# Self-attention with split half-precision products: the second row product and its maximum placed earlier, and the output normalisation shared out differently among ScalarE, GpSimd and VectorE

## The edit

In a head, TensorE issues the second row product straight after key tile 1, where it stood after key tile 2, and VectorE takes its maximum before `product_rest`, where it stood after. The normalisation of the outputs is rearranged. Before, the projected rows went to z, the aggregation of all four tiles' statistics came in head 10, ScalarE scaled and shifted z (heads 13, 14), and GpSimd multiplied by gamma and added into X (heads 14, 15). After, the projected rows stay in y; VectorE aggregates and negates the mean tile by tile right after its statistics (heads 3, 5, 7, 9); ScalarE writes z = y - mean (heads 4, 6, 8, 10); GpSimd multiplies by gamma (heads 8, 12); VectorE multiplies by 1/deviation and adds into X in one instruction per tile, two tiles at the end of head 13 and two at the end of head 0 of the next batch.

```diff
--- before.py
+++ after.py
@@ -241,7 +241,7 @@
         ln_x = LayerNorm(core, ctx, "a_lnx", 1e-5, NT - TT)
         x_shift = sb("x_shift", [P, NT - TT])
         ln_y = LayerNorm(core, ctx, "a_lny", 1e-6)
-        less_mean, y_shift = sb("less_mean", [P, TT]), sb("y_shift", [P, TT])
+        less_mean = sb("less_mean", [P, TT])
         xn = sb("xn", [P, TT, D])
         xnT = sb("xnT", [P, 2, DC, S], F16)
         y_base, y, z = sb("y_base", [P, TT, D]), sb("y", [P, TT, D]), sb("z", [P, TT, D])
@@ -285,7 +285,7 @@
         av_full, av_taken = sem("av_full"), sem("av_taken")
         y_based, beta_added = sem("y_based"), sem("beta_added")
         x_normed, xn_free, y_seeded, y_rooted = sem("x_normed"), sem("xn_free"), sem("y_seeded"), sem("y_rooted")
-        y_normed, z_added = sem("y_normed"), sem("z_added")
+        y_means, y_centred, z_made = sem("y_means"), sem("y_centred"), sem("z_made")
 
         ROW, ST, AV, JOB = 0, 2, 5, 6
         PARTS = ((0, 0), (0, 1), (1, 0))
@@ -513,12 +513,12 @@
                         if ahead:
                             product(("qk", b, h), h % 2, (c + 2) % HC, bank_of["qk", h])
                         key_tile(b, h, 1)
+                        if more or c + 1 < HC:
+                            rows((c + 1) % HC, 2 * (h % 2) + 1, pair_no(b, h, 1))
                         if h == TURN_ROWS and more:
                             pe.wait_ge(xn_rows, b + 2)
                             turn_rows(b, 0, bank_of["rows", 0])
                         key_tile(b, h, 2)
-                        if more or c + 1 < HC:
-                            rows((c + 1) % HC, 2 * (h % 2) + 1, pair_no(b, h, 1))
                         if h in TURN and h != TURN_ROWS and (h > 1 or finish):
                             turn_heads(b, h, TURN[h], bank_of["turn", h])
                         key_tile(b, h, 3)
@@ -611,15 +611,13 @@
                     if TT - 1 in tiles:
                         last.then_inc(xn_rows, 1)
 
-                def normalise_outputs(half):
-
-                    if half == 0:
-                        act.wait_ge(y_rooted, 1)
-                        act.sem_inc(y_rooted, -1)
-                    for t in (2 * half, 2 * half + 1):
-                        last = nc.scalar.activation(z[:, t, :], z[:, t, :], ACT.Identity, scale=ln_y.rstd[:, t:t + 1],
-                                                    bias=y_shift[:, t:t + 1])
-                    last.then_inc(y_normed, 1)
+                def centre(t):
+
+                    act.wait_ge(y_means, 1)
+                    act.sem_inc(y_means, -1)
+                    centred = nc.scalar.activation(z[:, t, :], y[:, t, :], ACT.Identity, bias=less_mean[:, t:t + 1])
+                    if t % 2:
+                        centred.then_inc(y_centred, 1)
 
                 def batch(b, finish, more):
                     for h in range(H):
@@ -640,8 +638,8 @@
                         if h in TURN and h != TURN_ROWS and (h > 1 or finish):
                             heads_out(TURN[h], bank_of["turn", h])
                         powers(h, 3)
-                        if finish and h in (13, 14):
-                            normalise_outputs(h - 13)
+                        if finish and h - 2 in PROJ_B:
+                            centre(PROJ_B[h - 2])
                         if h == TURN_ROWS:
                             heads_out(TURN[h], bank_of["turn", h])
                         if b == 0 and h == 8:
@@ -732,12 +730,12 @@
                     if half == 0 and t == 0:
                         dve.wait_ge(y_based, 1)
                         dve.sem_inc(y_based, -1)
-                    nc.vector.tensor_tensor((y, z)[half][:, t, :], ps[:, JOB + bank, 0:D], (y_base, y)[half][:, t, :],
+                    nc.vector.tensor_tensor(y[:, t, :], ps[:, JOB + bank, 0:D], (y_base, y)[half][:, t, :],
                                             ALU.add).then_inc(projected, 1)
 
                 def centre(t):
 
-                    nc.vector.scalar_tensor_tensor(out=z[:, t, :], in0=z[:, t, :], scalar=ln_y.mean_var[:, t, 0:1], in1=gam[:],
+                    nc.vector.scalar_tensor_tensor(out=z[:, t, :], in0=y[:, t, :], scalar=ln_y.mean_var[:, t, 0:1], in1=gam[:],
                                                    op0=ALU.subtract, op1=ALU.mult)
 
                 def add_to_rows(b, tiles):
@@ -756,10 +754,6 @@
                         before = (h - 1) % H
                         projected = before in (PROJ_A, PROJ_B)[before in PROJ_B] and (finish or h - 1 in PROJ_A and h > 1)
                         new_values = before in VALUES and (finish if h == 0 else more or h - 1 < NEXT)
-
-                        if b >= 2 and h == 3:
-                            dve.wait_ge(z_added, 2)
-                            dve.sem_inc(z_added, -2)
 
                         def projection():
                             half = 1 if before in PROJ_B else 0
@@ -774,16 +768,12 @@
                         if new_values:
                             values_rest(*VALUES[before], bank_of["v", VALUES[before]])
                         if finish and h == 10:
-                            for t in range(TT):
-                                nc.vector.bn_aggr(ln_y.mean_var[:, t, :], ln_y.stats[:, t, :])
-                            dve.drain()
-                            nc.vector.tensor_scalar(less_mean[:], ln_y.mean_var[:, :, 0], -1.0, None, ALU.mult)
                             rsqrt_seed(nc, dve, ln_y)
                             dve.drain().then_inc(y_seeded, 1)
+                        if more or c + 1 < HC:
+                            row_max((c + 1) % HC, 2 * (h % 2) + 1)
                         if more or h < NEXT:
                             product_rest(h % 2, (c + 2) % HC, bank_of["qk", h])
-                        if more or c + 1 < HC:
-                            row_max((c + 1) % HC, 2 * (h % 2) + 1)
                         if h == TURN_ROWS and more:
                             rows_rest(0, bank_of["rows", 0])
                         rest(b, h)
@@ -807,9 +797,22 @@
                         if finish and before in PROJ_B:
                             t = PROJ_B[before]
                             dve.drain()
-                            nc.vector.bn_stats(ln_y.stats[:, t, :], z[:, t, :])
-                            if t == TT - 1:
-                                dve.drain()
+                            nc.vector.bn_stats(ln_y.stats[:, t, :], y[:, t, :])
+                            dve.drain()
+                            nc.vector.bn_aggr(ln_y.mean_var[:, t, :], ln_y.stats[:, t, :])
+                            dve.drain()
+                            nc.vector.tensor_scalar(less_mean[:, t:t + 1], ln_y.mean_var[:, t, 0:1], -1.0, None, ALU.mult)
+                            dve.drain().then_inc(y_means, 1)
+                        if finish and h == 13:
+                            dve.wait_ge(z_made, 2)
+                            dve.sem_inc(z_made, -2)
+                        if finish and h == 13:
+                            dve.wait_ge(y_rooted, 1)
+                            dve.sem_inc(y_rooted, -1)
+                        if finish and h == 13:
+                            add_to_rows(b - 1, (0, 1))
+                        if b >= 2 and h == 0:
+                            add_to_rows(b - 2, (2, 3))
 
                 nc.vector.memset(v_hi[:, :, :, HD:HD + 1], 1.0)
                 nc.vector.memset(qd[:], 0.0)
@@ -866,14 +869,13 @@
                 for b in range(1, B - 1):
                     batch(b, finish=True, more=True)
                 batch(B - 1, finish=True, more=False)
-                dve.wait_ge(z_added, 2)
-                dve.sem_inc(z_added, -2)
+                add_to_rows(B - 2, (2, 3))
                 divide(H - 1)
                 add_projection(0, PROJ_A[0], bank_of["proj", 0])
                 for h, t in PROJ_B.items():
                     add_projection(1, t, (h // 2) % 2)
                 dve.drain()
-                ln_y.statistics(dve, lambda t: z[:, t, :])
+                ln_y.statistics(dve, lambda t: y[:, t, :])
                 ln_y.inverse_root(dve)
                 for t in range(TT):
                     centre(t)
@@ -901,7 +903,7 @@
                 def add_beta(b, half):
                     seq = X[:, b * TT:(b + 1) * TT, :][:, halves[half], :]
                     nc.gpsimd.tensor_tensor(seq, seq, each(bet), ALU.add)
-                    if half and b == B - 1:
+                    if half:
                         pool.drain().then_inc(beta_added, 1)
 
                 def diagonals(c, part, no):
@@ -925,14 +927,12 @@
                     nc.gpsimd.tensor_tensor(p_lo[:, h % 2, 2:KT, :], probs[:, h % 2, 2:KT, :], p_hi[:, h % 2, 2:KT, :],
                                             ALU.subtract).then_inc(p_made_pool, 1)
 
-                def add_outputs(b, half):
-
-                    pool.wait_ge(y_normed, 1)
-                    pool.sem_inc(y_normed, -1)
```

(14 more changed lines are left out.)

## What the kernel has to compute

```python
def _L0_attn_ref(x, w_q, w_k, w_v, w_proj, b_proj, ln_gamma, ln_beta):
    q = split_heads(x @ w_q)
    k = split_heads(x @ w_k)
    v = split_heads(x @ w_v)
    attn = jnp.einsum('bnqd,bnkd->bnqk', q, k) * HEAD_DIM ** (-0.5)
    attn = jax.nn.softmax(attn, axis=-1)
    o = jnp.einsum('bnqk,bnkd->bnqd', attn, v)
    o = o.transpose(0, 2, 1, 3).reshape(x.shape[0], x.shape[1], NUM_HEADS * HEAD_DIM)
    y = o @ w_proj + b_proj + x
    mean, var = jnp.mean(y, -1, keepdims=True), jnp.var(y, -1, keepdims=True)
    return (y - mean) * jax.lax.rsqrt(var + EPS) * ln_gamma + ln_beta

x = x + _L0_attn_ref(_layernorm(x), ...)
x = x + _L0_xattn_ref(_layernorm(x), ctx_1024, ctx_1024, ...)
x = x + _L0_ffn_ref(_layernorm(x), ...)
...
```

## Where the time went without the edit

| | before |
|---|---|
| median of three runs | 2021.91 us |
| the profiled execution's own time | 2020.81 us |
| its span in the profile | 2019.1 us |
| TensorE (PE) busy over the span | 1640.5 us, 81% |
| VectorE (DVE) busy | 1427.3 us, 71% |
| ScalarE (ACT) busy | 1237.3 us, 61% |
| GpSimd (POOL) busy | 897.2 us, 44% |
| mean granted clock of TensorE | 0.896 |

### One profiled run, no edit

The page is one execution under the profiler, slowest core; times in us unless marked ns, Lnnn a source line. Parts: engine busy times, 40 slices in busy tenths (PEclk is TensorE's granted clock), DMA queues, the critical chain, the costliest instruction groups (busy, mean ns, idle before and its releaser), DMA issues. The chain is left out here.

```text
span 2019.1 us, 39904 instructions
## 1 busy us (share of the span) xinstructions
PE 1640.5 (81%) x13396; PEld 1068.5 (53%) x13396; DVE 1427.3 (71%) x3033; ACT 1237.3 (61%) x2330; POOL 897.2 (44%) x884
## 2 busy tenths in 40 slices
PE   3889999999999999999579997223554699896777
PEld 1456666666666666666357775122332466665433
DVE  6977777777777777777444678686782777876765
ACT  2767777777777777777334585544784444444745
POOL 0656676676766666676400000037443456552000
PEclk9999999999999999999867899555776799996799
DMA  6223232323222222323121221245013202221002
GB/s 211 59 58 71 58 72 59 68 62 71 60 66 65 66 64 60 69 59 72 30 90 65 77 97 55 95 153 190 11 43 91 87 26 38 36 27 22 1 12 72
DMA packets 171121, 135.65 MB, mean 67 GB/s; under 512 B 82259, under 2 KB 153782, under 8 KB 170678
## 3 DMA queue, kind: packets, MB, share of 16 engines
q1 hardware_dynamic: 165558, 118.59, 22.2%
q0 software_dynamic: 5376, 14.69, 3.7%
HBM read 61.92 MB, written 12.58 MB: 37 GB/s over the span
## 5 line engine op out<-in xcount | busy, mean ns | idle before, releaser
L710 DVE TENSOR_REDUCE a_top<-ps 128x2 f32<-128x1024 f32 x256 | 312.3, 1220 | 156.7 <-DVEq L709 156.4
L914 POOL TENSOR_TENSOR a_ops<-a_ident_down,a_top 64x256 f16<-64x256 f32 x256 | 259.9, 1015 | 322.5 <-DVE a_top L710 313.5
L598 ACT ACTIVATE a_p_hi<-ps 128x512 f16<-128x512 f32 x512 | 313.2, 612 | 90.8 <-ACTq L596 90.5
L599 ACT ACTIVATE a_probs<-ps 128x512 f32<-128x512 f32 x512 | 318.4, 622 | 0.0
L925 POOL TENSOR_TENSOR a_p_lo<-a_probs,a_p_hi 128x1024 f16<-128x1024 f32 x128 | 272.2, 2127 | 23.0 <-issue 9.1
L474 PE MATMUL ps<-a_ops 128*128 128x512 f16 x512 | 194.3, 380 | 13.1 <-PEq L469 11.4
L494 PE MATMUL ps<-a_v_hi,a_p_hi 128*128 128x65 f16 x2048 | 200.0, 195 | 3.8 <-PEq L487 3.8
L497 PE MATMUL ps<-a_v_lo,a_p_hi 128*128 128x64 f16 x2048 | 200.1, 193 | 0.0
L498 PE MATMUL ps<-a_v_hi,a_p_lo 128*128 128x65 f16 x2048 | 200.1, 194 | 0.0
L494 PEld LDWEIGHTS ps<-a_v_hi,a_p_hi 128*128 128x128 f16 x2048 | 188.2, 98 | 18.9 <-issue 5.1
L497 PEld LDWEIGHTS ps<-a_v_lo,a_p_hi 128*128 128x128 f16 x2048 | 187.3, 99 | 14.1 <-issue 0.3
(11 more groups left out here) (517 smaller groups left out, 3682.9 us busy)
## 6 DMA issues: line engine op xcount, KB each, us to landing
a_ops<-a_qk SPq DMA_DIRECT2D x384, 128.0 KB, 2.4
f_w<-in_L_ffn_W_dram SPq DMA_DIRECT2D x16, 1024.0 KB, 7.5
a_qd<-a_qk SPq DMA_DIRECT2D x128, 64.0 KB, 2.2
g_stage<-in_L_attn_gp_w_dram SPq DMA_DIRECT2D x8, 1024.0 KB, 6.2
X<-in_x_dram SPq DMA_DIRECT2D x8, 512.0 KB, 10.2
expert_rows<-gate_u SPq DMA_DIRECT2D x8, 512.0 KB, 3.0
g_stage<-in_L_attn_dp_w_dram SPq DMA_DIRECT2D x8, 512.0 KB, 7.5
expert_out<-e_c_out SPq DMA_DIRECT2D x8, 512.0 KB, 2.9
```

The lines of the kernel that those rows point to most:

```text
L598: nc.scalar.activation(p_hi[:, h % 2, k, :], scores, ACT.Exp, bias=PROBS_UP, scale=score_scale)
L599: nc.scalar.activation(probs[:, h % 2, k, :], scores, ACT.Exp, bias=PROBS_UP, scale=score_scale).then_inc(powers_made, 1)
L710: nc.vector.tensor_reduce(top[:, c % 2, 2 * pair:2 * pair + 2], ps[:, ROW:ROW + 2, :], AX.X, ALU.max).then_inc(row_taken, 1)
L914: made = nc.gpsimd.tensor_tensor(ops[other, c % 2, i, B_Q, part * HALF:(part + 1) * HALF].rearrange("p (j q) -> p j q", q=HD), ident_down[ ...
```

## Measured

Change in run time: +1.4%.

The changed kernel takes 2052.86 us (median of four runs, 2051.46 to 2053.80), beside 2021.36 us for the kernel before (2019.88 to 2023.51): ratio 1.0144, 95% interval 1.0115 to 1.0174. Two more runs of the changed kernel took 2037.13 us (the profiled one) and 2042.29 us. It is slower by about 1.5%, where the prediction had 2017 us. Measured again it takes 2049.70 us beside 2021.06 us, ratio 1.0136 (1.0098 to 1.0175).

A forecast was written before the change was run, and what follows sets the result against it. TensorE was taken to set the pace in the heads' stage, so only its waits count, 17 us. The terms -7 - 1 + 2 + 1 = -5 us gave 2017.0 us, between 2012.0 and 2023.0.

The forecast's parts named there:

- the two adds onto the rows fall where VectorE idles: In the heads' stage, adds moved to VectorE fall in its idle time; no term in the sum.
- the bank of the turned rows in head 11: TensorE's 6 waits for the low part of the turned rows, 2.1 us: 1 us of them comes back.
- the waits for the diagonals: TensorE's 11 waits for diagonals GpSimd builds from row maxima, 10.3 us: 7 us come back through the earlier maximum.
- the cost of the early mean: Mean and negation in head 9 delay head 10's first maximum about 0.5 us: 0.3 us in each of seven batches, 2 us.
- the last batch: Two heads there have no product between the row products and lose up to 1 us together.
- the signal between the engines: Earlier row product has 0.18 us left; 0.1 us short in some 115 heads gives about 2028 us; slower by over 0.2%: 0.16.
- the later layers do the same work: The tail and the layers after the heads' stage do the same work; no term in the sum.

## Review

### Why the prediction was wrong

**The step that failed: "the two adds onto the rows fall where VectorE idles".** The prediction priced two adds of 128x256 at an idle place (two pairs per batch) as nothing. The place was idle for VectorE, but GpSimd ran its own 2.1 us subtraction there, and the adds did not both run beside it: they took 2.75 us a pair (mean of the 28 adds in the stage 1446 ns, against 478 ns for the same instruction with GpSimd idle). The next head's first row maximum came late, and TensorE, which sets the pace, waited 1.1 us for its banks in front of the second row product. That makes +1.29 us at head 13 and +1.13 us at head 0 in nearly every batch. This is the main cause: with the same four adds put at a place where GpSimd waits, the pair took 0.87 us, the stage gave back 14.4 of its 18.0 us, and the kernel took 2036.15 us instead of 2052.86 us. All 24 adds that then met an idle GpSimd took 474 to 481 ns. Their place in VectorE's order was not the fault by itself: with the adds gone from the end of head 13, VectorE idled for 1.22 us before the maximum of head 14, and a pair of 0.87 us would have fitted.

The Trainium skill, "SBUF — State Buffer", section "Who interferes with whom", says that a VectorE instruction with two inputs in SBUF contends with a GpSimd instruction that reads SBUF, that the port pair they share is an exclusive lock, and that issue order decides who blocks. The traces agree: the adds read z and X from SBUF, the second of the pair ended 0.28 us after GpSimd's subtraction did, and a VectorE addition of 128x256 with one input in PSUM kept its time (0.41 us at 357.25 us, inside a GpSimd multiplication of 1.27 us that began at 356.89). The rows needed for this were in reach before the change: in the kernel before, VectorE idled from 385.40 to 386.87 us at this place, and GpSimd was busy from 383.83 to 385.95 and from 386.11 to 388.23 us.

**Missed: the first batch.** With the earlier row product alone, batch 0 was 2.7 us longer while batches 1 to 6 together were 2.0 us shorter. At the end of its heads 1 to 6 VectorE takes up to five statistics of the later sequences (1.72 us) ahead of the next head's first maximum, so it is late there; the prediction took its slack from head 9 of a later batch, which has none of them. The waits of the row product from 56 to 108 us rose from 3.9 to 7.1 us. The changed kernel's batch 0 is 3.5 us longer in one execution and 2.7 us in another; the 0.9 us between them are granted clock, 0.76 and 0.88 from 108 to 122 us. In it VectorE goes from one instruction to the next with no gap:

```profile
64.64 1.72 DVE L786 BATCH_NORM_STATS2 a_lnx_stats<-X 128x6 f32<-128x256 f32 x5
66.28 1.21 DVE L708 TENSOR_REDUCE a_top<-ps 128x2 f32<-128x1024 f32 x1
```

**Missed: the bank of the turned rows in head 11.** With the maximum ahead of it, the product rest frees its bank later, and TensorE's turned rows wait for that bank: seven waits of 0.7 us, 5.1 us, where the prediction had 1 us gained. Head 11 to 12 is 0.86 us longer in most batches.

**Right: the waits for the diagonals.** The prediction counted 7 us back from them. From 110 us on they fell from 10.3 us to nothing in the changed kernel, and to 1.4 us with the earlier row product alone. With that part alone the time from head 9 to head 11 became 1.07 us shorter in each of batches 1 to 6.

**Too small: the cost of the early mean.** The prediction had the mean and its negation hold the first maximum of head 10 back by about 0.5 us, and TensorE lose 0.3 us of it in each of seven batches, 2 us. The delay came as said, but TensorE lost all of it: head 10 to 11 gains 0.71 us without them and 0.18 us with them, 0.53 us, about 3.7 us in seven batches.

**Right: the last batch.** The prediction had two of its heads lose up to 1 us. Their waits in front of the second row product grew from 0.57 us each to 1.19 and 1.00 us.

**Right: the signal between the engines.** The strongest counter-case named was that only 0.18 us is left for it, which would have cost about 0.1 us in each of 115 heads. It did not happen: in batch 2, heads outside the places named above differ by 0.01 us or less. The time did end on that side, by another way.

**Wrong: "the later layers do the same work", taken as the same time.** They do the same work, but some 10 to 13.5 us of the measured 28.6 to 31.5 us lie in them. With the changed kernel at its longer level the granted clock from 80 to 240 us behind the start of these layers is 0.87, at its shorter level 0.95, and TensorE is busy for 142 to 150 of those 160 us; 10.0 of the 11.5 us between the two executions come up to the end of these first layers. The kernel before has both levels too: of its 44 timed runs 9 lie at 2033.59 to 2037.00 us and the others at 2018.64 to 2023.51. The changed kernel was at the longer level in 8 of 10 runs. Why it gets there so much more often is open. A later start is not shown to be the reason: delayed by 4 us, the kernel before stayed at the shorter level in all ten runs; delayed by 18.4 us it was at the longer in four of nine. The three kernels with the new normalisation were there in 24 of 27 runs, and with the earlier row product alone it was three of ten. On one chip alone it was 16 of 17 runs with the new normalisation, against 7 of 27 before and 3 of 10 with the earlier row product alone. That ties it to the normalisation, and no run here shows by what. (The kernel with the new normalisation alone is counted at the longer level in all its 7 runs because what follows the stage took 1033.1 us in its profile, as in the longer profile of the changed kernel, 1033.8 us, and not 1024.8 us as before.)

**The size.** Stage: adds +14.3 us (about 1.13 us in six batches and 1.29 us in six, one of them 1.01), batch 0 +3.5 us (0.9 us of it clock), everything else together +0.2 us, sum 18.0. The gain foreseen for heads 9 to 12 was eaten by the statistics of head 9 and the wait of head 11 (-0.36 - 0.17 + 0.86 us). Later layers some +10 to +13.5 us, with the lower granted clock.

### What to carry to other kernels

An idle stretch of one engine is free only if the work put there does not share anything with what another engine runs at that time: before moving a two-input VectorE operation, lay GpSimd's timeline over the place, and put the operation where GpSimd itself waits. In a chain where each bank is reused twice a head, look at the slack of the special heads (first batch, heads with statistics or turns) and not at that of a usual one. And after a long dense stage, count the layers behind it by their granted clock and not by their work; two profiles of one program differed there by 11.5 us here, and the whole change in the stage was 18.

### What the runs showed of the hardware that was not expected

- A VectorE add of 128x256 with both inputs in SBUF takes 478 ns alone and up to 2404 ns beside a GpSimd subtraction of 128x1024. The pair started at 392.08 us and GpSimd at 392.16, so the first add ran and the second stood until GpSimd's end at 394.55; GpSimd's own instruction grew from 2.13 to 2.39 us.
- VectorE's 128x1024 subtraction, which now runs beside GpSimd's diagonals, grew from a mean of 1225 to 1342 ns: 127 of them, 15 us of busy time. In most heads VectorE idles for over 1 us before the next maximum and this costs nothing; where it has no gap, as ahead of the adds at head 13, what follows comes some 0.12 us later.
- The same program had its later layers run in 1003.5 and in 1015.0 us, with the granted clock of one 160 us stretch at 0.95 and 0.87 and equal waits of TensorE in the stage before it.
- The same program up to the end of the heads' stage had a batch 0 that differed by 0.9 us between two executions, at a granted clock of 0.88 and 0.76 from 108 to 122 us.
